# First cross attention: squares folded from 77 to 39 on GpSimd before VectorE sums them

## What was changed

GpSimd, after the squares of a sequence, adds the last 38 of each head's 77 squares onto the first 38, in place; square 38, the middle one, stays as it is. VectorE then sums 39 values for each head where it summed 77. A new semaphore, `folded`, tells VectorE that the fold is done.

```diff
+        FOLD = S // 2
...
+            folded = t.count("folded")
...
                         pool.wait_ge(e1_ready.sem, n + 1)
                         pool.tensor_tensor(e1sq[n % 2][:, :, :], e1[n % 2][:, :, :], e1[n % 2][:, :, :], ALU.mult).then_inc(e1sq_ready.sem, 1)
+                        pool.wait_ge(e1sq_ready.sem, n + 1)
+                        squares = e1sq[n % 2]
+                        pool.tensor_tensor(squares[:, :, 0:FOLD], squares[:, :, 0:FOLD], squares[:, :, S - FOLD:S], ALU.add).then_inc(folded.sem, 1)
...
                         v.tensor_reduce(z1[:, n % GB, :], e1[n % 2][:, :, :], AX.X, ALU.add)
-                        dve.wait_ge(e1sq_ready.sem, n + 1)
-                        v.tensor_reduce(s2[:, n % GB, :], e1sq[n % 2][:, :, :], AX.X, ALU.add).then_inc(sums_ready.sem, 1)
+                        dve.wait_ge(folded.sem, n + 1)
+                        v.tensor_reduce(s2[:, n % GB, :], e1sq[n % 2][:, :, 0:S - FOLD], AX.X, ALU.add).then_inc(sums_ready.sem, 1)
```

## The computation

```python
qk = jnp.einsum('bhqd,bhkd->bhqk', Q, K)
scores = qk / math.sqrt(dk)
mean_sim = scores.mean(axis=(-2, -1))
max_sim = scores.max(axis=-1).mean(axis=-1)
probs = jax.nn.softmax(scores, axis=-1)
entropy_proxy = jnp.var(probs, axis=-1, ddof=1).mean(axis=-1)
feats = jnp.stack([mean_sim, max_sim, entropy_proxy], axis=-1)
...
t = jnp.exp(log_t)[..., None]
attn_scores = qk / (2.0 * t)
attn = jax.nn.softmax(attn_scores, axis=-1)
```

## Baseline

| | before |
|---|---|
| median of 3 runs | 1808.71 us (1807.11 to 1822.44) |
| the profiled execution, its time / span | 1806.68 us / 1805.0 us |
| TensorE matmuls busy | 1614.2 us (89%) |
| VectorE busy | 1260.7 us (70%) |
| ScalarE busy | 1204.4 us (67%) |
| GpSimd busy | 482.5 us (27%) |
| granted TensorE clock, mean | 0.94 |

### One profiled run, no edit

The page is one execution under the profiler, slowest core; times in us unless marked ns, Lnnn a source line. Parts: engine busy times, 40 slices in busy tenths (PEclk is TensorE's granted clock), DMA queues, the critical chain, the costliest instruction groups (busy, mean ns, idle before and its releaser), DMA issues. The chain is left out here.

```text
span 1805.0 us, 28890 instructions
## 1 busy us (share of the span) xinstructions
PE 1614.2 (89%) x10524; PEld 952.5 (53%) x10524; DVE 1260.7 (70%) x1701; ACT 1204.4 (67%) x2569; POOL 482.5 (27%) x402
## 2 busy tenths in 40 slices
PE   5999999999999985888888798999999999699975
PEld 2344444444443432666665644766776767366654
DVE  1877777776777769888824655666666667588854
ACT  3778878777887763788883266566656666377754
POOL 2111011111101115766740001222222223255530
PEclk9999999999999995899997589999999999799997
DMA  4000001000000003000000000000000000000001
GB/s 134 1 12 1 0 6 25 1 0 0 0 1 0 1 1 77 8 5 9 2 2 1 1 1 1 1 1 1 1 1 1 1 1 2 8 9 9 2 1 47
DMA packets 30529, 16.99 MB, mean 9 GB/s; under 512 B 8545, under 2 KB 29246, under 8 KB 30398
## 3 DMA queue, kind: packets, MB, share of 16 engines
q1 hardware_dynamic: 27710, 10.52, 2.3%
q10 hardware_dynamic: 2688, 4.72, 0.7%
HBM read 13.14 MB, written 2.10 MB: 8 GB/s over the span
## 5 line engine op out<-in xcount | busy, mean ns | idle before, releaser
L2254 POOL TENSOR_TENSOR self_probs<-self_probs,self_rz 128x1024 f32<-128x1024 f32 x64 | 121.4, 1897 | 450.5 <-DVE self_rz L2285 450.5
L558 POOL TENSOR_SCALAR gru_decay<-gru_zgate 128x512 f32<-128x512 f32 x96 | 75.5, 787 | 564.5 <-ACT gru_zgate L509 538.5
L2229 ACT ACTIVATE self_probs<-self_scores,self_neg 128x128 f32<-128x128 f32 x512 | 179.7, 381 | 20.7 <-DVE self_neg L2280 20.7
L417 PE MATMUL gru_gate<-gru_xn,gru_whg 128*128 128x512 f32 x384 | 182.6, 598 | 3.5 <-DVE gru_xn L605 3.5
L421 PE MATMUL gru_hid<-gru_xn,gru_whg 128*128 128x512 f32 x384 | 181.3, 595 | 0.0
L1387 ACT ACTIVATE x_pt<-x_turned 77x512 f32<-77x512 f32 x256 | 137.7, 586 | 62.0 <-PE x_turned L1284 60.8
L429 PE MATMUL gru_out<-gru_y,gru_wo 128*128 128x512 f32 x384 | 178.1, 599 | 0.7 <-DVE gru_y L635 0.7
L1284 PE MATMUL x_turned<-const_ident,x_probs 128*77 128x128 f32 x1024 | 144.8, 286 | 23.4 <-POOL x_probs L1436 12.9
L1284 PEld LDWEIGHTS x_turned<-const_ident,x_probs 128*77 128x77 f32 x1024 | 117.4, 152 | 74.8 <-POOL x_probs L1436 28.1
L630 DVE SCALAR_TENSOR_TENSOR gru_ghid<-gru_hid,gru_half_c,gru_sighid 128x512 f32<-128x512 f32 x96 | 71.8, 748 | 109.1 <-ACT gru_sighid L510 109.0
L417 PEld LDWEIGHTS gru_gate<-gru_xn,gru_whg 128*128 128x128 f32 x384 | 72.7, 191 | 94.9 <-issue 94.3
(11 more groups left out here) (440 smaller groups left out, 3496.2 us busy)
## 6 DMA issues: line engine op xcount, KB each, us to landing
gru_whg<-in_L_attn_Whg ACTq DMA_DIRECT2D x4, 768.0 KB, 8.6
x0e_ctx_in<-in_ctx SPq DMA_DIRECT2D x16, 154.0 KB
gru_xin<-in_x SPq DMA_DIRECT2D x8, 256.0 KB, 2.8
out<-moe_y SPq DMA_DIRECT2D x8, 256.0 KB
gru_wo<-in_L_attn_Wo ACTq DMA_DIRECT2D x4, 384.0 KB, 9.8
selfe_raw<-in_L_attn_Wq SPq DMA_DIRECT2D x1, 512.0 KB, 4.5
selfe_raw<-in_L_attn_Wk SPq DMA_DIRECT2D x1, 512.0 KB, 5.6
selfe_raw<-in_L_attn_Wv SPq DMA_DIRECT2D x1, 512.0 KB, 6.8
```

Of the source, the lines that this page charges most:

```text
L417: mm(ps_gate[n % 2][:, :], whg[:, l, k, DI + c * P:DI + (c + 1) * P], xn[u][:, k, :], start=(k == 0), stop=(k == KH - 1))
L2229: last = f(probs[n % 2][:, a, jj, :], ps_s[:, a, jj * T:(jj + 1) * T], ACT.Exp, bias=neg[n % 2][:, a, jj:jj + 1], accum_out=z[n % 2][:, a, ...
L2254: pool.tensor_tensor(probs[n % 2][:, :, :, :], probs[n % 2][:, :, :, :], whole, ALU.mult).then_inc(pn_ready.sem, 1)
```

## Expected

No engine alone bounds the first cross attention: VectorE at the start, then VectorE, ScalarE and TensorE near 85%, waiting for one another. Terms of -5, +3 and -3 us make -5 us: 1804 us, range 1794 to 1816.

## Timing with the edit

New time over old: 1.0064, so slower.

The changed kernel took 1821.46 us (median of 13 runs, 1815.65 to 1829.48) against 1808.71 us (median of 13, 1805.10 to 1822.44) for the kernel before on the same chips. The ratio is 1.0064, with a 95% interval of 1.0040 to 1.0088: 12 us slower, clearly, though less than 1%. Its profiled execution took 1821.46 us, span 1819.8 us; before, 1806.68 and 1805.0.

A forecast was written before the change was run, and what follows sets the result against it.

The forecast's parts named there:

- the contrary case: First cross attention: where GpSimd's gap is under 1.3 us, keys and rate product come late; +14 us net, 1822 us.
- room before the squares: GpSimd's idle time before its squares, 1.6 us per sequence, holds the 1.3 us fold on average but not in each.
- The early sequences: About 8 sequences at the start, VectorE full: its 0.65 us saving per sequence counts whole, -5 us.
- The later sequences: The other 21 sequences, where VectorE already waits for scores: 0.15 us gained each, -3 us.
- 720 to 740 us: Three sequences where GpSimd is busy 18.33 of 20 us: about 1 us lost each, +3 us.
- The fold's size: GpSimd's addition of 608 elements: 1.66 ns an element and 0.19 us fixed, so 1.2 us.
- the fold's latency: VectorE's reduction comes one sequence after the squares, so the addition's latency is not on its path.

## Afterwards

### Why the prediction was wrong

**What was forecast:** 1804 us, within 1794 to 1816. The kernel took 1821.46 us, close to the 1822 us of the contrary case that the prediction named and left outside its range: GpSimd runs in order, and the rate product comes late. That case had the right path. That its number fits so well is in part luck: it charged half of the fold in 21 sequences, wherever the gap before the squares is too short, and no part of it was the clock.

**The step that failed: room before the squares was counted as room for the fold.** The prediction read 1.6 us of idle time of GpSimd in front of each sequence's squares and said that it holds 1.3 us of fold on average. But the fold stands behind the squares, in front of the expansion of the next keys and the product with the rate. In that stretch GpSimd waited only once a group, before a small product of queries and keys. This is the row for the kernel before between 740 and 850 us (in total, times, longest us):

```profile
POOL x_qk L1439 <- DVE x_ks L1517: 7.9, 4, 3.9
```

In three sequences of four there was no gap, so all of the fold went into the distance from the squares to the product with the rate (from 3.99 to 5.53 us in one sequence). ScalarE's second exponential waits for that product, and the turns of TensorE for the exponential. The idle time lies before the squares because they wait for ScalarE's first exponential. When the same fold was moved into that gap, behind the keys and the product, the ratio fell from 1.0064 to 0.9992, with GpSimd's work unchanged and GpSimd busy 27.50 us of a group of 28.50. **The main cause of the measured loss is that the fold delays the product with the rate:** with the fold moved behind the expansion of the keys alone, ahead of the product, the ratio was still 1.0057 and the stage's last six groups of four sequences, from about 720 us on, took 195.8 us, against 179.5 us with it behind both and 180.3 us in the kernel before (194.9 in the changed one).

The delays show in who waits for GpSimd's product, in the lists on the distances' tile. Before, then after (us, times):

```profile
  ACT x_probs L1377: 0.6, 1
```

```profile
  ACT x_probs L1379: 6.8, 9
```

The same wait tells the other kernels apart. It is 5.9 to 6.8 us in the four that are slower (the changed one, the fold into a spare tile that nothing reads, the fold behind the keys only, the clamp replaced), and at most 1.6 us in the four that are not.

6.8 us of direct waits do not make 14.6 us in the six groups. Behind them stand the waits of TensorE for ScalarE, and TensorE's clock: at one place of the changed kernel (774 us) it fell to half after 4 us in which TensorE was busy 1.96 us and stayed there for 10 us, in which VectorE and ScalarE waited 3.7 and 5.5 us for TensorE. Worked out from the granted clock of each group (time x (1 - clock) x 2), the six groups hold 33 us at half clock before, 58 us after, and 25 us with the fold behind keys and product. A group at full clock took 31.0 us after, against 28.2 and 30.0 us before; at mixed clock up to 34.1, against up to 32.0. How much of the 14.6 us is the clock's and how much plain waiting was not tested by itself, since no run held the clock. One trace bears on it. With VectorE's clamp on the temperatures replaced by a reduction, and the fold where the change has it, the six groups held 36 us at half clock, near the 33 us of before, and still took 189.5 us, 9.2 us more than before. As an estimate from these single executions, some 9 us came without more time at half clock, and the other 5 us went with 22 us more of it (58 against 36). By this estimate the clock adds to the loss and is not most of it.

**The early sequences.** The prediction gave them -5 us, as VectorE is full there. VectorE's relief was real: with the sum alone halved and no fold, they took 34.7 us instead of 38.1, so -3.4 us. In the changed kernel they took 37.9 us: the fold, which also stands ahead of the next keys, gave 3.2 us back (34.7 again with the fold behind the keys). The sum had no term for that.

**The later sequences.** -3 us was expected of VectorE's relief; with the sum alone halved it was 0 (180.3 us both times), for the reason that the prediction named, VectorE waits for scores. +3 us was allowed for 720 to 740 us, and the loss wasn't confined to that window but came in five of the six groups, 14.6 us in all. Together the forecast of -5 us met a change of about +12.

**The fold's size** was put at 1.2 us, from a line through GpSimd's squares and its expansion of the keys. It took 1.48 us, 2.13 ns an element where the line had 1.66. Why an addition of two ranges costs more an element than a square was not tested; the same addition into a tile of its own took 1469 ns, so it isn't the writing in place. With 8 of the 16 heads folded (0.83 us) the ratio was 0.9997, so the size matters: what is shorter passes almost unseen. The Trainium skill, "GPSIMD Engine Reference", section 3.1, gives 4497 ns for an addition of 2048 float32 elements with two inputs, about 2.2 ns an element; the 2.13 ns here agree with it. The estimate by that figure is 1.34 us for 608 elements, nearer to the 1.48 us than the line was.

**What held.** The sum of the squares comes a sequence later, and the fold's latency isn't on its path: with the fold going to a tile that nothing reads the kernel was as slow (1.0080), and where VectorE did wait 12.4 us for it, with the fold behind the keys and the product, nothing was lost (0.9992). The Trainium skill, "PSUM — Partial Sum Buffer", under "Engine vs sequencer instructions", says that the queues of ScalarE, VectorE and GpSimd are strictly first in, first out; the trace agrees: with the fold ahead of it the product with the rate, which doesn't read the squares, started 5.53 us after them where it had started after 3.99.

### What to carry to other kernels

Idle time on an in-order engine belongs to the place where it stands: new work fits into it only if it is issued there. For each instruction behind the new one ask who waits for it and how much room it has; here the product with the rate had almost none, and the same fold two places later cost nothing. A delay that widens a gap of TensorE can cost more than itself, if the clock then falls; and shortening an engine pays only in stretches where that engine is full.

### What was not expected of the hardware

VectorE's clamp of 64 temperatures, SBUF to SBUF, has a fixed amount of work and took very different times. The tile's rows, of the kernel before, of the changed one, and with the reduction in its place:

```profile
L1528 DVE TENSOR_SCALAR x_lt<-x_lt x8: 195/195/196, 715.5 to 921.8; 128x64 f32<-128x64 f32 x8
```

```profile
L1533 DVE TENSOR_SCALAR x_lt<-x_lt x8: 195/1054/1308, 714.3 to 937.7; 128x64 f32<-128x64 f32 x8
```

```profile
L1533 DVE TENSOR_REDUCE x_lt<-x_lt x8: 219/220/221, 715.0 to 928.7; 128x64 f32<-128x64 f32 x8
```

One case in the changed kernel's order of time:

```profile
808.81 2.25 POOL L1429 TENSOR_TENSOR x_probs<-x_dist,x_rt 128x1232 f32<-128x1232 f32 x1
...
809.80 1.31 DVE L1533 TENSOR_SCALAR x_lt<-x_lt 128x64 f32<-128x64 f32 x1
```

The clamp starts during GpSimd's product and ends at 811.11 us, just after the product ends (811.06). The reductions and the PSUM-reading operations of VectorE kept their lengths beside GpSimd (1427 and 1441 ns). The Trainium skill, "SBUF — State Buffer", section "Who interferes with whom", has VectorE in its two-port modes and GpSimd contend for one shared pair of ports, which one of them holds for a whole instruction while the other is blocked, and has reductions never contend; the lengths agree with both (195 to 1054 ns, and 220 ns as a reduction). It isn't what made this kernel slower, as the kernel was as slow (1.0073) with the reduction in its place, but it is a price that a busier GpSimd brings to VectorE unseen.
